# Another instruction order for an attention pipeline of sixteen batches, with the inverse square root of its layer norm moved from GpSimd to VectorE

## The chip, the cores and the metric

The kernel runs on one core of one Trainium2 chip. The metric is the device time of one execution in microseconds (us); lower is better. The kernel before was run three times: 4020.44, 4022.52 and 4024.32 us, median 4022.52.

A core has five engines that run side by side and meet only at semaphores. PE (TensorE) does matmuls and transposes and writes to PSUM. DVE (VectorE), ACT (ScalarE) and POOL (GpSimd) do element-wise work. SP (SyncE) issues the DMAs here. Each engine works through its own queue strictly in order, so an instruction that waits holds everything behind it on the same engine.

## What is computed

The input `x` is 16 batches of 512 tokens by 256 features. It is layer-normed (without weights), and two branches read the normed tensor: full attention with 16 heads of 16 and rotary embedding, and a stack of two local-attention and feed-forward layers. The result is the sum of `x` and both. Cut to the branch that the change touches:

```
xn  = layernorm(x)                                   # eps 1e-5, over 256 features
qkv = einsum('bld,ed->ble', xn, w_qkv)               # q, k, v: 16 heads of 16
q, k = rope(q), rope(k)
scores = einsum('blhd,bmhd->bhlm', q, k) * 16**-0.5
out = einsum('bhlm,bmhd->blhd', softmax(scores), v)
attn = einsum('bld,ed->ble', out, w_out)
return x + attn + ffn(xn)                            # ffn: two layers, in a phase of its own
```

## The kernel before

The program has two phases, one after the other. `full_attention_phase` computes `xn` and `x + attn` for every batch and stores them to HBM; `layers_phase` computes the two layers of the other branch from `xn` and adds them. The change lies in the first phase alone, which takes about the first 1155 of 4022 us.

The phase works batch by batch, with three batches in flight at once. The block of batch i holds three streams:

- **T** finishes batch i-1: the last group of four heads (group 3) and the output projection.
- **B** does the main part of batch i: scores and softmax of its 16 heads in four groups of four.
- **A** prepares batch i+1: load, layer norm, transposes, the Q, K and V projections, rotation, and the stacking of Q and K in SBUF.

Each stream consists of steps. One step has a part on several engines, and the table `order` spells out, for each engine, the order in which the parts of one block are issued. A word such as `B.M1,4,0` is a stream, a step and its indices. The steps that matter:

- `LX`, `LS`, `XR` (SP): load `x` to `xin`, store `xn`, load `x` again to `xr` for the final addition.
- `LN,0`, `LN,1`, `LN,2`: layer norm. Statistics on DVE, then `rstd` on POOL (seven small operations, lines 701 to 707), then the normalisation on DVE (line 630).
- `XT`: `xn` is transposed by PE (line 440), copied by ACT (line 542), and its low half formed by DVE (line 635).
- `PQ,0`, `PQ,1`: Q and K projection on PE (line 450), two products on DVE (lines 644 and 645), their sum on POOL (line 711).
- `SP,0`, `SP,1` (a step, not the engine SP): the high half by ACT (line 555), the low half by POOL (line 715).
- `ST,0` to `ST,7` (engine SP, line 740): three DMAs each copy these halves into `QT` (0 to 3) and `KT` (4 to 7). `M1,0,0` of the next block waits for all 24.
- `PV`: V projection (PE line 459, ACT line 549).
- `M1,h,u`: 32 tiles of scores per block for the row maxima: two matmuls on PE (line 469), one reduction of 128x1024 on DVE (line 650).
- `MM,g`: the maxima of a group are transposed by PE (line 478), copied by ACT (line 560) and written by two DMAs on SP into a row of `QT` (line 758). `M2,g,..` waits for them.
- `M2,g,kt,u`: 32 tiles of scores less the maximum (PE line 488) with the exponential on ACT (line 572). `MV,g,kt,u`: their product with V (PE line 497), copied out by ACT once per group (line 579). `MO,g`: transpose and division (PE 507, DVE 657 and 659).
- `MT`, `MP`: transposes and output projection (PE 514 and 523, ACT 584, DVE 666 and 674).

M1, M2, XT, PQ, PV, MT and MP tiles share **three PSUM slots** p0, p1, p2, each of 128x1024. The planner `PsumPlan` walks the PE order and gives each tile the slot used longest ago, so the slots go round in turn: a tile can be written only when the tile three before it in the PE order has been read out. MM, MV and MO share two smaller slots, o0 and o1.

The blocks of batches 0 to 14 hold an A stream (15 blocks); the loop `pairs` repeats two of them six times.

Of the kernel before, what the change touches and what calls it, by code (L numbers as in the profile page):

```python
# [292 lines left out]
def full_attention_phase(nc, counts, x, w_qkv, w_out, out, attn_res):  # L293
# [38 lines left out]
        "DVE": """B.M1,0,0 B.M1,0,1 A.LN,0 B.M1,1,0 B.M1,1,1 B.M1,2,0 B.M1,2,1 A.LN,2 B.M1,3,0 B.M1,3,1 B.M1,4,0 A.XT B.M1,4,1 B.M1,5,0
               T.MO,3 B.M1,5,1 A.PQ,0 T.MT A.PQ,1 B.M1,6,0 T.MP B.M1,6,1 B.M1,7,0 B.M1,7,1 B.M1,8,0 B.M1,8,1 B.M1,9,0 B.M1,9,1
               B.M1,10,0 B.M1,10,1 B.M1,11,0 B.M1,11,1 B.MO,0 B.M1,12,0 B.M1,12,1 B.M1,13,0 B.M1,13,1 B.M1,14,0 B.M1,14,1 B.M1,15,0
               B.M1,15,1 B.MO,1 B.MO,2""",
# [1230 lines left out]
```

## Time and profile before

| | before |
|---|---|
| median of three runs | 4022.52 us |
| the profiled execution's own time | 4024.32 us |
| its span | 4022.5 us |
| mean granted clock of PE | 0.954 |
| PE busy over the span | 3525.9 us (88%) |
| DVE busy over the span | 2649.0 us (66%) |
| ACT busy over the span | 2150.1 us (53%) |
| POOL busy over the span | 1524.5 us (38%) |

The trace shows one execution. A row of the timeline gives the start in us from the beginning of the span, the duration from the start of the first to the end of the last instruction that it merges, the engine, the line of the kernel, the operation, the tile written and the tiles read, and the count; in brackets, how long the engine stood idle before it and what ended that. PE rows overlap, since matmuls are pipelined; the distance between starts is the pace. The granted clock of PE is a fraction of 2.4 GHz: 1.00 is the full clock, 0.50 is 1.2 GHz.

### The profile page before, as it was taken

How to read it: one execution, taken by the hardware profiler on the slowest of the kernel's cores; microseconds unless marked ns; L12 is line 12 of the kernel's file. 1: busy time of each engine (PE TensorE's matmuls, PEld its weight loads, DVE VectorE, ACT ScalarE, POOL GpSimd, SP SyncE). 2: the span in 40 equal slices, each digit the busy share in tenths (PEclk: the TensorE clock that was granted, in tenths of full speed). 3: DMA queues.
4: the chain of work that ended last, by engine and by line, in shares of the span. 5: the costliest groups of instructions: out<-in, count | busy, mean ns of one | idle time of the engine just before them, and what ended most of it. 6: DMA issues, size and time to landing. Idle time of an engine off the chain costs nothing.

```text
span 4022.5 us, 74042 instructions
## 1 busy us (share of the span) xinstructions
PE 3525.9 (88%) x26976; PEld 2106.8 (52%) x26976; DVE 2649.0 (66%) x4194; ACT 2150.1 (53%) x2586; POOL 1524.5 (38%) x1584
## 2 busy tenths in 40 slices
PE   2888888888866899999999999758999999999999
PEld 1223323232224566766667666526666676667666
DVE  4778778787744677666766675355667666776664
ACT  0656565656533455556555555333555555555554
POOL 1111112121014355554455454234444554555443
PEclk7999999999977899999999999878999999999999
DMA  2222222322120000110011001200100110001101
GB/s 55 49 58 57 53 58 53 67 46 64 38 76 6 22 25 23 34 35 25 23 34 33 27 23 29 79 16 9 36 25 23 34 34 26 23 23 34 36 19 35
DMA packets 157747, 147.50 MB, mean 37 GB/s; under 512 B 11676, under 2 KB 156112, under 8 KB 157648
## 3 DMA queue, kind: packets, MB, share of 16 engines
q1 hardware_dynamic: 157648, 146.17, 13.6%
q8 instruction: 64, 1.05, 0.1%
q14 instruction: 35, 0.29, 0.0%
HBM read 78.79 MB, written 33.55 MB: 28 GB/s over the span
## 4 chain that ended last, share of the span: by engine, by line
issue 36%; POOL 25%; PE 7%; DVE 2%; POOLq 1%; ACT 0%; DMA 0%; DVEq 0%; SPq 0%; ACTq 0%
POOL f_u L1424 6%; POOL f_u L1429 6%; POOL f_hT_l L1440 4%; POOL f_Pl L1448 3%; POOL f_xb L1456 2%; POOL f_Pl L1450 2%; PE f_p L978 1%; PE f_p L1059 1%; PE f_p L1078 1%; POOL f_mark_l L1445 1%; POOL f_qst L1434 1%; PE f_p L1100 1%; DVE f_negm L1310 0%; PE f_p L1004 0%; POOLq L1444 0%
## 5 line engine op out<-in xcount | busy, mean ns | idle before, releaser
L650 DVE TENSOR_REDUCE m_negm<-m_p 128x2 f16<-128x1024 f32 x512 | 608.7, 1222 | 169.9 <-PE m_p L469 168.1
L572 ACT ACTIVATE m_Pr<-m_p 128x1024 f32<-128x1024 f32 x512 | 500.5, 1020 | 163.7 <-PE m_p L488 159.3
L1424 POOL TENSOR_TENSOR f_u<-f_u,f_bt 128x1024 f32<-128x1024 f32 x128 | 302.1, 2360 | 612.4 <-DVE f_bt L1282 612.4
L1059 PE MATMUL f_p<-f_vl,f_Pl 128*128 128x65 f32 x3584 | 430.2, 280 | 16.4 <-POOL f_Pl L1450 16.4
L1059 PEld LDWEIGHTS f_p<-f_vl,f_Pl 128*128 128x128 f32 x3584 | 418.5, 196 | 27.6 <-issue 26.7
L1181 ACT ACTIVATE f_Pl<-f_p 128x896 f32<-128x896 f32 x256 | 220.4, 914 | 329.3 <-PE f_p L1045 219.9
L1440 POOL TENSOR_TENSOR f_hT_l<-f_hp,f_hT_h 128x512 f16<-128x512 f32 x192 | 222.0, 1156 | 409.3 <-ACT f_hp L1204 408.1
L978 PE MATMUL f_p<-f_wq_h,f_xT_h 128*128 128x512 f16 x768 | 296.5, 386 | 75.3 <-DVE f_mark_x L1268 47.3
L497 PE MATMUL m_o<-m_Pr,m_vm 128*32 128x512 f32 x2048 | 341.4, 645 | 12.9 <-ACT m_Pr L572 12.9
L1196 ACT ACTIVATE f_G<-f_p,f_bias 128x512 f32<-128x512 f32 x192 | 131.4, 685 | 347.6 <-PE f_p L1100 347.6
L1310 DVE TENSOR_REDUCE f_negm<-f_p 128x4 bf16<-128x1024 f32 x256 | 295.9, 1223 | 15.4 <-PE f_p L1011 15.4
L1100 PE MATMUL f_p<-f_xhT_h,f_w_h 128*128 128x512 f16 (+1 forms) x768 | 295.0, 384 | 6.9 <-DVE f_mark_h L1376 4.9
L978 PE MATMUL f_p<-f_wq_l,f_xT_h 128*128 128x512 f16 x768 | 294.9, 384 | 0.0
L978 PE MATMUL f_p<-f_wq_h,f_xT_l 128*128 128x512 f16 x768 | 294.4, 383 | 0.0
L1100 PE MATMUL f_p<-f_xhT_h,f_w_l 128*128 128x512 f16 (+1 forms) x768 | 294.1, 383 | 0.0
L1100 PE MATMUL f_p<-f_xhT_l,f_w_h 128*128 128x512 f16 (+1 forms) x768 | 293.4, 382 | 0.0
L1429 POOL TENSOR_TENSOR f_u<-f_u,f_rn 128x1024 f32<-128x1024 f32 x128 | 243.2, 1900 | 87.4 <-DVE f_mark_v L1300 87.4
L469 PE MATMUL m_p<-m_KT,m_QT 48*128 48x512 f16 x1024 | 192.4, 398 | 80.6 <-DMA m_KT<-m_lo 31.4
L1273 DVE TENSOR_REDUCE f_ss<-f_sq 128x16 f32<-128x1024 f32 x128 | 156.1, 1219 | 153.5 <-ACT f_sq L1145 153.5
L1321 DVE RECIPROCAL f_rden<-f_p 128x8 f32<-128x8 f32 x128 | 26.6, 208 | 334.9 <-PE f_p L1059 334.9
L488 PE MATMUL m_p<-m_QT,m_KT 49*128 49x512 f16 x1024 | 192.1, 391 | 61.7 <-DVE m_negm L650 35.7
L1383 DVE SCALAR_TENSOR_TENSOR f_hp<-f_p,f_bias,f_G 128x512 f32<-128x512 f32 x192 | 141.2, 747 | 151.0 <-ACT f_G L1196 97.5
(222 smaller groups left out, 7839.8 us busy)
## 6 DMA issues: line engine op xcount, KB each, us to landing
f_xs<-out SPq DMA_DIRECT2D x32, 512.0 KB, 4.8
f_xr<-out SPq DMA_DIRECT2D x32, 512.0 KB, 4.4
f_xh<-attn_res SPq DMA_DIRECT2D x32, 512.0 KB, 3.9
out<-f_xb SPq DMA_DIRECT2D x32, 512.0 KB, 3.2
m_xin<-in_L_attn_x SPq DMA_DIRECT2D x16, 512.0 KB, 3.9
out<-m_xn SPq DMA_DIRECT2D x16, 512.0 KB, 3.0
m_QT<-m_hi SPq DMA_DIRECT2D x128, 64.0 KB
m_KT<-m_hi SPq DMA_DIRECT2D x128, 64.0 KB
```

The source lines that it names most:

```text
L469: mm = pe.matmul(psum[w.slot("M1", h, u)][:, e * T:(e + 1) * T], QT[I.par][e * S:e * S + KR, pr, t * P:(t + 1) * P], KT[I.par][e * S:e * S ...
L497: mm = pe.matmul(psum[w.slot("MV", g)][j * VW:(j + 1) * VW, :], vm[I.par][:, kt, g * HG + j, :], Pr[kt % 2][:, j, :], start=(kt == 0), sto ...
L572: act.activation(Pr[kt % 2][:, 2 * u:2 * u + 2, :].rearrange("p h t -> p (h t)"), psum[w.slot("M2", g, kt, u)][:, :], ACT.Exp).then_inc(*w ...
L650: dve.tensor_reduce(negm[:, t, pr // 2, :, pr % 2], psum[w.slot("M1", h, u)][:, :].rearrange("p (a k) -> p a k", a=2), AX.X, ALU.max, nega ...
L978: mm = pe.matmul(psum[w.slot(key, t)][:, i * INNER:(i + 1) * INNER], a_[:, c, at], b_[:, c, n0:n0 + INNER], start=(c == 0 and k == 0), sto ...
L1059: mm = pe.matmul(psum[w.slot("PV", hp)][:, e * T + t * (DH + 1):e * T + (t + 1) * (DH + 1)], Pl[h % 4][:, at * W:(at + 1) * W], vl[:, j, h ...
L1100: mm = pe.matmul(psum[w.slot("W1", f)][0:rows(f), g * T:(g + 1) * T], a_[:, c, hidden(g, f)], b_[:, c, :], start=(c == 0 and k == 0), stop ...
L1181: act.activation(Pl[h % 4][:], psum[w.slot("L2", h)][:, 0:NK], ACT.Exp, scale=1 / KBOOST)\
L1310: dve.tensor_reduce(negm[:, :, h], psum[w.slot("L1", h)][:, :].rearrange("p (n k) -> p n k", n=NT), AX.X, ALU.max, negate=True).then_inc(* ...
L1424: pool.tensor_tensor(u[t][:], u[t][:], bt[:], ALU.add).then_inc(*bt_used.up(I))
L1429: pool.tensor_tensor(u[t][:].rearrange("p (h d) -> p h d", d=DH), u[t][:].rearrange("p (h d) -> p h d", d=DH), rn[:, t, :].unsqueeze(2).to ...
L1440: pool.tensor_tensor(hT_l[0:n, f, :], hp_[f % 2][0:n, :], hT_h[0:n, f, :], ALU.subtract).then_inc(*hl_ready.up(I))
```

## The change

Three things are done at once in the first phase.

First, the table `order` is replaced. The A stream moves from the first third of the block to its second half on every engine, and the interleaving of T and B on PE changes. On SP, `A.LX` moves behind `B.MM,0`, all stacking DMAs move behind `B.MM,2`, the last two stacking steps stand behind `B.MM,3`, and `A.LS` is last. `T.XR` is gone.

Second, `rstd` is computed on DVE by the function `rsqrt` (an initial guess from the bits, three Newton steps) instead of by POOL with a power and one Newton step.

Third, `xin` becomes two buffers, one per batch parity, and the final addition reads `xin` itself; the second load `XR` and the buffer `xr` are gone. Every `M1` and `M2` tile waits for `stacked` and `mrow_done`, where before only the first tile of a batch or group did. Two waits on `rden_late` are gone, on ACT ahead of `PV` and on SP ahead of `ST,0`.

```diff
     order = {
-        "PE": """T.M2,3,0,0 B.M1,0,0 B.M1,0,1 T.M2,3,0,1 T.M2,3,1,0 T.M2,3,1,1 T.MV,3,0,0 T.MV,3,0,1 B.M1,1,0 T.MV,3,1,0 T.MV,3,1,1
+        "PE": """T.M2,3,0,0 T.M2,3,0,1 T.M2,3,1,0 T.M2,3,1,1 T.MV,3,0,0 T.MV,3,0,1 B.M1,0,0 B.M1,0,1 T.MV,3,1,0 T.MV,3,1,1 T.M2,3,2,0
...
+               B.M2,1,1,0 B.M1,9,0 B.M1,9,1 A.XT B.M2,1,1,1 B.MV,1,0,0 B.MV,1,0,1 B.MO,0 B.M1,10,0 B.M1,10,1 A.PQ,0 A.PQ,1 B.M1,11,0
+               A.PV B.M1,11,1 B.M1,12,0 B.M1,12,1 B.MM,2 B.M2,1,2,0 B.M2,1,2,1 B.MV,1,1,0 B.MV,1,1,1 B.M2,1,3,0 B.M1,13,0 B.M2,1,3,1
+               B.M1,13,1 B.M1,14,0 B.MV,1,2,0 B.MV,1,2,1 B.MV,1,3,0 B.MV,1,3,1 B.M2,2,0,0 B.M2,2,0,1 B.M1,14,1 B.M1,15,0 B.MO,1
+               B.M2,2,1,0 B.M2,2,1,1 B.MV,2,0,0 B.MV,2,0,1 B.M1,15,1 B.M2,2,2,0 B.M2,2,2,1 B.MV,2,1,0 B.MV,2,1,1 B.M2,2,3,0
+               B.M2,2,3,1 B.MM,3 B.MV,2,2,0 B.MV,2,2,1 B.MV,2,3,0 B.MV,2,3,1 B.MO,2""",
...
-        "POOL": """A.LN,1 A.PQ,0 A.PQ,1 A.SP,0 A.SP,1""",
-        "SP": """A.LX T.XR A.LS B.MM,0 A.ST,0 A.ST,1 B.MM,1 A.ST,2 T.MP A.ST,3 A.ST,4 B.MM,2 A.ST,5 A.ST,6 A.ST,7 B.MM,3""",
+        "POOL": """A.PQ,0 A.PQ,1 A.SP,0 A.SP,1""",
+        "SP": """B.MM,0 A.LX T.MP B.MM,1 B.MM,2 A.ST,0 A.ST,1 A.ST,2 A.ST,3 A.ST,4 A.ST,5 B.MM,3 A.ST,6 A.ST,7 A.LS""",
     }
...
-        xin, xr = sb("xin", [P, NT, D], F32), sb("xr", [P, NT, D], F32)
+        xin = [sb(f"xin{p}", [P, NT, D], F32) for p in range(2)]
...
             def m1(I, h, u):
-                if h == u == 0:
-                    pe.wait_ge(*stacked.at(I, stacked.per))
+                pe.wait_ge(*stacked.at(I, stacked.per))
                 pe.wait_ge(*w.is_free("M1", h, u))
...
             def m2(I, g, kt, u):
-                if kt == u == 0:
-                    pe.wait_ge(*mrow_done.at(I, 32 * (g + 1)))
+                pe.wait_ge(*mrow_done.at(I, 32 * (g + 1)))
...
             def pv(I):
-                if I.id not in ("A_0", "A_1"):
-                    act.wait_ge(*rden_late.before(I, 2))
                 act.wait_ge(*w.is_full("PV"))
...
-                (ln_statistics, None, ln_apply)[part](I, link)
+                (ln_statistics, ln_rsqrt, ln_apply)[part](I, link)
...
+            def ln_rsqrt(I, link):
+                link(dve.tensor_scalar(var[:], mv[:, :, 1], EPS, None, ALU.add))
+                rsqrt(dve, link, var[:], rstd[:], tmp[:])
...
-                dve.wait_ge(*xr_loaded.at(I, 16))
                 dve.scalar_tensor_tensor(res[:].rearrange("p t d -> p (t d)"), psum[w.slot("MP")][:, :], 1 / WSCALE,
-                                         xr[:].rearrange("p t d -> p (t d)"), ALU.mult, ALU.add)\
+                                         xin[I.par][:].rearrange("p t d -> p (t d)"), ALU.mult, ALU.add)\
                     .then_inc(*w.frees("MP"))
...
-                if k == 0 and I.id not in ("A_0", "A_1"):
-                    hold(rden_late.before(I, 2))
                 hold(lo_ready.at(I, i + 1))
...
             def lx(I):
-                if not I.first:
-                    hold(xn_ready.before(I, 1))
-                sp.dma_start(xin[:], x_v[I.b]).then_inc(*x_loaded.up(I, 16))
-
-            def xr_(I):
-                hold(res_ready.at(I, 0))
-                sp.dma_start(xr[:], x_v[I.b]).then_inc(*xr_loaded.up(I, 16))
+                if I.id not in ("A_0", "A_1"):
+                    hold(res_ready.before(I, 2))
+                sp.dma_start(xin[I.par][:], x_v[I.b]).then_inc(*x_loaded.up(I, 16))
```

Two places show what the new table does to the queues. On SP, the end of a block reads as follows before: the last five stacking steps (`m_KT1`, `m_QT1`), the DMAs of `MM,3` (`m_mT`), then the loads of the next block.

```order
L740 DMA m_KT1<-m_lo1 8x8x512
L279 REGISTER_ALU
L758 DMA m_QT0<-m_mT 1x2x512 x2
L740 DMA m_KT1<-m_hi1 8x8x512 x2
L740 DMA m_KT1<-m_lo1 8x8x512
L740 DMA m_KT1<-m_hi1 8x8x512 x2
L740 DMA m_KT1<-m_lo1 8x8x512
L740 DMA m_KT1<-m_hi1 8x8x512 x2
L740 DMA m_KT1<-m_lo1 8x8x512
L279 REGISTER_ALU
L758 DMA m_QT0<-m_mT 1x2x512 x2
```

And of the changed kernel, the same queue at the end of a block: steps `ST,5`, `MM,3`, `ST,6`, `ST,7` and the store of `xn`.

```order
L712 DMA m_KT1<-m_hi1 8x8x512 x2
L712 DMA m_KT1<-m_lo1 8x8x512
L279 REGISTER_ALU
L726 DMA m_QT0<-m_mT 1x2x512 x2
L712 DMA m_KT1<-m_hi1 8x8x512 x2
L712 DMA m_KT1<-m_lo1 8x8x512
L712 DMA m_KT1<-m_hi1 8x8x512 x2
L712 DMA m_KT1<-m_lo1 8x8x512
L279 ISA
L721 DMA out<-m_xn 128x4x256
```

Six stacking DMAs have moved from ahead of the DMAs of `MM,3` to behind them.

On DVE, the layer norm before stands in two pieces among the first reductions of a block, with POOL's part between them:

```order
L622 BN_AGGR m_mv<-m_stats 128x2 x4
L650 TENSOR_REDUCE m_negm<-m_p0 128x2
L650 TENSOR_REDUCE m_negm<-m_p2 128x2
L650 TENSOR_REDUCE m_negm<-m_p0 128x2
L650 TENSOR_REDUCE m_negm<-m_p2 128x2
L630 TENSOR_SCALAR m_xn<-m_xin,m_mv,m_rstd 128x256 x4
```

In the changed kernel it is one piece between the reduction of `M1,8,1` and that of `M1,9,0`; after `BN_STATS` and `BN_AGGR` come these, of which the Newton step of three rows is repeated three times:

```order
L619 TENSOR_SCALAR m_var<-m_mv 128x4
L241 TENSOR_SCALAR m_tmp<-m_var 128x4
L242 TENSOR_SCALAR m_rstd<-m_tmp 128x4
L244 TENSOR_TENSOR m_tmp<-m_rstd 128x4
L245 SCALAR_TENSOR_TENSOR m_tmp<-m_tmp,m_var 128x4
L246 SCALAR_TENSOR_TENSOR m_rstd<-m_tmp,m_rstd 128x4
...
L626 TENSOR_SCALAR m_xn<-m_xin1,m_mv,m_rstd 128x256 x4
L646 TENSOR_REDUCE m_negm<-m_p0 128x2
```

Twelve small operations have come onto DVE, each waiting for the one before, and the next reduction stands behind all of them.

## Rows read from the trace of the kernel before

**Rows 1.** Windows from one layer norm on DVE to the next.

```profile
core 0: us, PE busy (x) PEld busy (x) DVE busy (x) ACT busy (x) POOL busy (x), PEclk, DMA share, GB/s
...
346.42:410.23 63.81, 54.93 (x376) 19.39 (x376) 51.10 (x62) 39.86 (x46) 11.16 (x11) 0.99 0.26 59
...
673.83:737.98 64.15, 55.07 (x376) 19.64 (x376) 51.20 (x63) 40.38 (x47) 11.16 (x11) 0.99 0.25 57
...
sum 852.16, PE 733.64 PEld 254.35 DVE 664.88 ACT 522.39 POOL 145.14; mean PE 56.43 PEld 19.57 DVE 51.14 ACT 40.18 POOL 11.16
```

**Rows 2.** Timeline of PE, the block that starts at 670.83 us.

```profile
670.83 0.39 PE L488 MATMUL m_p<-m_QT,m_KT 49*128 49x512 f16 x2
...
674.29 1.06 PE L497 MATMUL m_o<-m_Pr,m_vm 128*32 128x512 f32 x8
...
697.70 0.39 PE L488 MATMUL m_p<-m_QT,m_KT 49*128 49x512 f16 x2
...
699.46 0.39 PE L469 MATMUL m_p<-m_KT,m_QT 48*128 48x512 f16 x2 [0.74 <-DVE m_res L674]
...
734.83 0.39 PE L488 MATMUL m_p<-m_QT,m_KT 49*128 49x512 f16 x2
...
738.66 1.93 PE L497 MATMUL m_o<-m_Pr,m_vm 128*32 128x512 f32 x8
```

**Rows 3.** Timeline of PE in another block: one step PQ.

```profile
427.19 0.38 PE L450 MATMUL m_p<-m_xT_h,m_wq_h 128*128 128x512 f16 x1 [0.16 <-DVE m_negm L650]
...
429.77 0.49 PE L514 MATMUL m_p<-m_identf,m_on 128*128 128x128 f32 x3
```

**Rows 4.** Timeline of DVE, the block of rows 2.

```profile
670.93 0.26 DVE L657 RECIPROCAL m_rden<-m_o 128x16 f32<-128x16 f32 x1 [4.65 <-PE m_o L507]
...
673.83 1.40 DVE L618 BATCH_NORM_STATS2 m_stats<-m_xin 128x6 f32<-128x256 f32 x4
...
675.36 0.28 DVE L622 BATCH_NORM_AGGREGATE m_mv<-m_stats 128x2 f32<-128x6 f32 x3
...
677.37 3.49 DVE L650 TENSOR_REDUCE m_negm<-m_p 128x2 f16<-128x1024 f32 x3 [0.42 <-PE m_p L469]
680.78 1.38 DVE L630 TENSOR_SCALAR m_xn<-m_xin,m_mv,m_rstd 128x256 f32<-128x256 f32 x4
...
691.39 1.22 DVE L644 TENSOR_TENSOR m_rc<-m_p,m_cos 128x1024 f32<-128x1024 f32 x1
...
699.89 1.23 DVE L650 TENSOR_REDUCE m_negm<-m_p 128x2 f16<-128x1024 f32 x1 [0.49 <-PE m_p L469]
```

**Rows 5.** Timeline of ACT: three exponentials in a run.

```profile
400.54 2.86 ACT L572 ACTIVATE m_Pr<-m_p 128x1024 f32<-128x1024 f32 x3 [0.19 <-PE m_p L488]
```

**Rows 6.** Timeline of POOL: PQ and SP of one batch.

```profile
435.90 2.36 POOL L711 TENSOR_TENSOR m_rc<-m_rc,m_rs 128x1024 f32<-128x1024 f32 x1 [1.04 <-DVE m_rs L645]
438.21 2.14 POOL L715 TENSOR_TENSOR m_lo<-m_rc,m_hi 128x1024 f16<-128x1024 f32 x1
```

**Rows 7.** Timeline of DVE in the second phase: the same function rsqrt, 128x4.

```profile
1935.30 1.02 DVE L244 TENSOR_TENSOR f_tmp<-f_rstd 128x4 f32<-128x4 f32 x1
...
1936.95 0.16 DVE L245 SCALAR_TENSOR_TENSOR f_tmp<-f_tmp,f_var 128x4 f32<-128x4 f32 x1
```

**Rows 8.** Timeline of SP's queue at the end of the block of rows 2.

```profile
721.71 1.37 SPq L740 DMA_DIRECT2D m_KT<-m_hi  x2
...
723.85 1.26 SPq L740 DMA_DIRECT2D m_KT<-m_hi  x2
...
725.88 1.26 SPq L740 DMA_DIRECT2D m_KT<-m_hi  x2
...
731.61 1.29 SPq L758 DMA_DIRECT2D m_QT<-m_mT  x2
```

**Rows 9.** Waits, 200:1200 us: who for whom, total us, times, longest.

```profile
PEld m_p L488 <- DMA m_QT<-m_mT: 12.7, 15, 0.9
```

**Rows 10.** Line 466, the wait for `stacked`: min/median/max ns on PE's queue.

```profile
L466 PEldq EVENT_SEMAPHORE  x10: 51/51/51, 51.4 to 1062.0; - x10
```

More of the change, by code:

```diff
@@ L332, in full_attention_phase @@
[L332 to L335, printed above, removed]
-        "POOL": """A.LN,1 A.PQ,0 A.PQ,1 A.SP,0 A.SP,1""",
@@ new lines, in full_attention_phase @@
+        "DVE": """B.M1,0,0 B.M1,0,1 B.M1,1,0 B.M1,1,1 B.M1,2,0 B.M1,2,1 B.M1,3,0 B.M1,3,1 T.MO,3 B.M1,4,0 B.M1,4,1 T.MT B.M1,5,0
+               B.M1,5,1 T.MP B.M1,6,0 B.M1,6,1 B.M1,7,0 B.M1,7,1 B.M1,8,0 B.M1,8,1 A.LN,0 A.LN,1 A.LN,2 B.M1,9,0 B.M1,9,1 A.XT B.MO,0
+               B.M1,10,0 B.M1,10,1 A.PQ,0 A.PQ,1 B.M1,11,0 B.M1,11,1 B.M1,12,0 B.M1,12,1 B.M1,13,0 B.M1,13,1 B.M1,14,0 B.M1,14,1
+               B.M1,15,0 B.M1,15,1 B.MO,1 B.MO,2""",
+        "POOL": """A.PQ,0 A.PQ,1 A.SP,0 A.SP,1""",
@@ L537, in _ @@
             act.wait_ge(const_done, 4)
[L538 removed]
+            act.wait_ge(ones_done, 2)
             def xt(I):
@@ L686, in _ @@
                 pool.memset(m[:], 1.0).then_inc(ones_done, 1)
-            for m, value in ((eps, EPS), (minus_half, -0.5), (one_half, 0.5), (three_halves, 1.5)):
-                pool.memset(m[:], value).then_inc(ones_done, 1)
-            pool.wait_ge(ones_done, 6)
-            def ln(I, part):
-                if part != 1:
-                    return
-                def link(ins):
-                    ins.then_inc(*rstd_link.up(I))
-                    pool.wait_ge(*rstd_link.now(I))
-                pool.wait_ge(*mv_ready.at(I, 1))
-                if not I.first:
-                    pool.wait_ge(*xn_ready.before(I, 1))
-                link(pool.tensor_tensor(var[:], mv[:, :, 1], eps[:], ALU.add))
-                link(pool.tensor_tensor(rstd[:], var[:], minus_half[:], ALU.pow))
-                link(pool.tensor_tensor(tmp[:], rstd[:], rstd[:], ALU.mult))
-                link(pool.tensor_tensor(tmp[:], tmp[:], var[:], ALU.mult))
-                link(pool.tensor_tensor(tmp[:], tmp[:], one_half[:], ALU.mult))
-                link(pool.tensor_tensor(tmp[:], three_halves[:], tmp[:], ALU.subtract))
-                pool.tensor_tensor(rstd[:], rstd[:], tmp[:], ALU.mult).then_inc(*rstd_ready.up(I))
             def pq(I, i):
@@ L715, in sp_ @@
                 pool.tensor_tensor(lo[i][:], rc[i][:], hi[i][:], ALU.subtract).then_inc(*lo_ready.up(I))
-            w.run({"LN": ln, "PQ": pq, "SP": sp_})
+            w.run({"PQ": pq, "SP": sp_})
         @block.sync
@@ L763, in mp @@
                 sp.dma_start(res_v[I.b], res[:]).then_inc(*res_stored.up(I, 16))
-            w.run({"LX": lx, "XR": xr_, "LS": ls, "ST": stack, "MM": mmax, "MP": mp})
+            w.run({"LX": lx, "LS": ls, "ST": stack, "MM": mmax, "MP": mp})
             end = Inst("after", 0, None)
```

41 lines of the change are left out of this document (15 added, 26 removed).

## The prediction

> **What bounds the kernel now.** I read the windows first [rows 1], one per block, cut at the layer norm on DVE. Thirteen blocks take 852.16 us, 65.55 us each. In a block PE is busy 56.43 us on average, DVE 51.14, ACT 40.18, POOL 11.16. No engine is full: a block is set by waits between PE, DVE and ACT that pass through the three PSUM slots, so its length depends on the order of the steps. Two of the shown windows have a granted clock of 0.99 and take 63.81 and 64.15 us; the other eleven take (852.16 - 127.96) / 11 = 65.84 us. The fall to half clock (there `MV` takes 1.93 us where it takes 1.06 at full clock [rows 2]) thus costs 1.9 us in the blocks that have it, and 1.6 us per block as a mean over all thirteen.
>
> The timelines give the durations. A tile M1 reaches DVE 0.43 us after PE starts it (699.46 and 699.89) [rows 2, 4]; reductions in a run follow each other every 1.14 us (3.49 for three whose last takes 1.23) and one alone takes 1.23 [rows 4]. Exponentials follow each other every 0.93 us [rows 5]. `MV` of one kt takes PE 1.0 us, a step PQ 2.6 us from its first matmul to the next step's (427.19 to 429.77) [rows 2, 3]. A pass of POOL over 128x1024 takes 2.36 or 2.14 us [rows 6]. Of a stacking step, SP spends 2.03 to 2.14 us on its three DMA issues, and the two of an `MM` take 1.29 us [rows 8]. Data are there at most 1.9 us after the last issue: `MM,3` ends its issues at 732.90, and the M2 that waits for it starts at 734.83 [rows 2, 8], where the DMA was the last thing awaited in 15 blocks [rows 9].
>
> **The change, walked through with these durations.** I count from the start of `T.M2,3,0,0` and give each tile of the new PE order the earliest start that its slot, its input and its engine's order allow. The same walk of the old order down to `B.M2,0,0,0` gives 26.1 us; the trace has 697.70 - 670.83 = 26.9 in a block with little half clock [rows 2]. So the walk is 0.8 us short there, and I add 0.8 to the new one.
>
> First stretch, 0 to 19.8 us. Four M2 tiles stand ahead of the first M1. They leave their slots at the pace of ACT, so `M1,0,0` starts at 2.95 instead of 0.2, and DVE, done with `MO,2` at 1.0, stands idle till 3.4. `MO,3` starts on PE at 12.1, `MT` at 13.6, `MP` at 17.1 and ends at 19.8. That the A stream is gone from here is why 19.8 stands against 26.9 before; its work has to come later.
>
> Second stretch, to 34.4 us. T and B alternate well till `MM,1` (26.1), and DVE ends the reduction of `M1,8,1` at 28.1. Now comes the layer norm in one piece. Statistics and aggregation take 1.9 us (673.83 to the end of the aggregation at 675.64), the normalisation 1.4 [rows 4]. Between them stand twelve small operations on DVE. The second phase runs the same function on the same shape: an operation of 0.16 us, one of 1.02 where it is disturbed [rows 7]. With the wait on its predecessor I take 0.25 each for 3.0 us; the bounds are 12 x 0.16 = 1.9 and 12 x 1.02 = 12.2 us, and the value is near the lower one because POOL has nothing to do at this place. DVE is through at 34.4. PE could fill `M1,9,0` at 32.5 and has it reduced from 34.4 on, 1.5 us later than without the layer norm: that is what moving rstd and gathering it costs. Before, POOL did it beside the reductions.
>
> By the Trainium skill, *VectorE: DVE Perf Modes*, section *The TRN2 errata*, a small operation of VectorE from SBUF costs 58 cycles plus one per element, about 0.065 us for four elements. That would make, as an estimate, 0.8 us for twelve and would take away most of the 1.5 us, some 20 us of the total; the trace has 0.16 us for one.
>
> Third stretch, 34.4 to 48.5 us, is set by DVE: `M1,9` (2.3), `XT` (1.4 with the wait for ACT), `MO,0` (0.65), `M1,10` (2.3), a wait of 0.4 for `PQ,0`, `PQ` (4.9), `M1,11` (2.3), together 14.2 us. ACT has only `XT`, one exponential, `SP,0` and `PV` in it, because `SP,0` stands ahead of `PV` and `MM,2` on ACT and waits for POOL's sum, which ends at 46.1.
>
> Fourth stretch, 48.9 to 67.6 us: twelve M2 tiles, one `SP`, one `MM` and one `OT` make 14 us for ACT, seven M1 tiles leave DVE half idle, and the last `MV`, `OT`, `MO,2` follow. `MM,3` has left ACT at 63.5; the next `T.M2,3,0,0` starts at 67.6. The old order's tail from `MM,3` is the same.
>
> The whole PE loop gives 67.6 us. The second loop runs through SP. POOL ends the first low half at 50.7 (`PQ,1`'s sum goes first, till 48.5). SP needs 8.2 us for `ST,0` to `ST,3` (59.2) and 4.1 for `ST,4` and `ST,5` (63.3), is then held by `MM,3` (63.5), issues it (64.9), `ST,6` and `ST,7` (69.1), and the data are there at 71.0. `M1,0,0` of the next block would start at 67.6 + 2.95 = 70.55 and so waits 0.5 us. The block is 68.1 us. SP has no slack left in this order, where before `ST,7` was issued by 727.9 (725.88 plus 2.0) and `M1,0,0` wanted after 734.83 [rows 2, 8].
>
> Three edits I cost at nothing. The load `XR` is gone, which nothing waited for. The 59 added waits per block on PE (31 for M1, 28 for M2) are passed ahead of the wait for the slot, so PE spends on them time in which it would wait anyway; if none were hidden, at the 0.051 us of such a wait [rows 10], they would cost 3 us a block, and that is in the upper end. `LX` now waits for `MP` (21.3) and lands by 26, ahead of 28.1; that cover is 2 us.
>
> Sum: 68.1 + 0.8 + 1.6 (half clock as before) = 70.5 us against 65.55, 4.95 us for each of 15 blocks, 74 us. On the profiled execution's 4024.3 us, 1.8 above the median shown, that is **4098 us**. Without the 0.8 and without SP's 0.5 it is 4078; with added waits half seen (1.5 us) 4121.
>
> **Rivals.**
>
> *SP or the clock makes it worse.* If POOL's sums or SP run late by 2 us or more, all of it lands on `M1,0,0`, since SP is the closed loop; or the sparse start of the block (PE waits for slots in most of the first 20 us) holds the half clock twice as long, 1.6 us more. Either gives 70.5 + 2 to 4, hence 4130 to 4160. For it: SP's queue is full from 50.9 to 69.1. Against: the trace shows every DMA issue at a steady 0.63 to 0.69.
>
> By the Trainium skill, *TensorE: Matmul & The Clock Gate*, section *What's actually happening*, the throttled clock is the default and activity releases it; that speaks for this rival, and one long fall in a block is what the windows show already.
>
> *Little changes.* The walk has errors of both signs over 75 tiles. Were its later part as much too long as its first part is short per us (3%, 2 us over 68), and SP no limit, the block would be 67.6 - 2 + 1.6 = 67.2 and the total 4049; a further 1.5 us, and it is no change, 4024.
>
> *Faster.* The clock is the mechanism here: the fall comes after `MO,2`, at the start of the block, where PE has few matmuls between waits. The new order puts four M2 in a row there and then alternates T and B. If that keeps the clock up, 1.6 us per block return; and DVE, idle 4.65 us ahead of each `MO,2` in both orders [rows 4] and about 14 us a block in all, would have to take the layer norm in its gaps. It decides if the block without half clock is under 65.5, that is, if the walk is 3.4 us too long; at 64.2 the total is 4024 - 15 x 1.35 = 4004. Against it: the gap of DVE lies at the block's end, not where the layer norm now stands.
>
> *The change does nothing to the limit*, because the phase is set by PE at 56 us busy: excluded by the two windows of 63.8 and 64.2 us with PE busy 55, which still hold 9 us of waits.
>
> **How the numbers follow.** Forecast (4050 to 4130) 0.63; worse 0.15; little to no loss (4032 to 4050) 0.08; within 0.2%, which is about what a measurement of this kernel can tell from no change (4014 to 4031), 0.06; faster 0.08. Slower is 0.63 + 0.15 + 0.08 = 0.86. The range is 4038 to 4152: it leaves out the faster and unchanged cases and a part of the worst.
>
> **What would show it.** Blocks of 69 to 72 us between two layer norms. DVE idle ahead of `M1,9,0`'s end but not between the first `BN_STATS` and the normalisation, 6 us apart. `M1,0,0` released by the DMA into `m_KT`, with SP issuing without a break over 18 us. ACT idle ahead of its step `SP,0` for several us, released by POOL. The second phase unchanged to the us. I am wrong if the blocks are below 67 us, if SP shows pauses ahead of `ST,6`, or if the granted clock in the blocks moves by more than 0.02.

## The result and the profile after

| | before | after |
|---|---|---|
| median of the runs, us | 4023.42 (4 runs) | 4159.8 (4158.6 to 4161.4, 4 runs) |
| ratio, 95% interval | 1 | 1.0342 [1.033, 1.0355] |
| span of the profiled execution, us | 4022.5 | 4159.9 |
| mean granted clock of PE | 0.954 | 0.946 |

The change costs 136 us. Slower was forecast, but by 74 us (4098), and 4159.8 lies outside the range of 4038 to 4152. All of the loss is in the first phase; the second, from its first instruction on DVE to the end, takes 2864 us where it took 2867. These are three of the windows of after, one per block, cut at the same layer norm as [rows 1], and their sum over fourteen blocks:

```profile
core 0: us, PE busy (x) PEld busy (x) DVE busy (x) ACT busy (x) POOL busy (x), PEclk, DMA share, GB/s
...
475.69:555.16 79.47, 63.99 (x384) 20.27 (x376) 53.34 (x74) 39.54 (x45) 8.93 (x4) 0.87 0.21 41
555.16:628.95 73.79, 59.83 (x380) 20.23 (x376) 53.13 (x74) 39.67 (x47) 8.92 (x4) 0.93 0.24 44
628.95:705.11 76.16, 60.11 (x384) 19.96 (x376) 53.15 (x75) 39.54 (x45) 8.93 (x4) 0.93 0.22 42
...
sum 1053.85, PE 837.16 PEld 282.29 DVE 745.32 ACT 555.04 POOL 125.04; mean PE 59.80 PEld 20.16 DVE 53.24 ACT 39.65 POOL 8.93
```

A block takes 1053.85 / 14 = 75.3 us where it took 65.55 and where 70.5 was forecast. The same fourteen blocks take 917.28 us before, so they hold the whole loss (136.6 us). PE's busy time grew by 3.4 us with the same work: its clock is lower. Of the two blocks of each turn of the loop one is 2 to 6 us longer than the other.

The block of 73.79 us, one of the shorter ones, taken apart. First SP's queue, from the first stacking DMA to the store of `xn`:

```profile
577.73 0.68 SPq L712 DMA_DIRECT2D m_QT<-m_hi  x1
...
591.26 1.30 SPq L726 DMA_DIRECT2D m_QT<-m_mT  x2
592.68 1.37 SPq L712 DMA_DIRECT2D m_KT<-m_hi  x2
...
596.12 0.61 SPq L712 DMA_DIRECT2D m_KT<-m_lo  x1
597.01 0.40 SPq L721 DMA_DIRECT2D out<-m_xn  x1
```

Then PE at the block's end, where L483 is `M2` and L465 is `M1`:

```profile
597.70 1.46 PE L483 MATMUL m_p<-m_QT,m_KT 49*128 49x512 f16 x6 [2.19 <-DMA m_QT<-m_mT]
...
600.12 2.21 PE L492 MATMUL m_o<-m_Pr,m_vm 128*32 128x512 f32 x8
602.25 1.04 PE L465 MATMUL m_p<-m_KT,m_QT 48*128 48x512 f16 x4
```

The weight load of `M1,0,0` (PEld are TensorE's weight loads):

```profile
602.25 0.13 PEld L465 LDWEIGHTS m_p<-m_KT,m_QT 48*128 48x128 f16 x4 [1.66 <-DMA m_KT<-m_lo]
```

And the windows of 4 us over the same stretch:

```profile
578.00:582.00 4.00, 3.40 (x22) 0.79 (x22) 2.45 (x3) 2.95 (x4) 0.00 (x0) 0.77 0.34 66
582.00:586.00 4.00, 3.12 (x28) 1.06 (x20) 3.03 (x3) 2.43 (x4) 2.13 (x1) 1.00 0.57 68
586.00:590.00 4.00, 3.63 (x30) 0.67 (x26) 2.27 (x4) 3.77 (x4) 0.00 (x0) 1.00 0.58 69
590.00:594.00 4.00, 3.20 (x22) 0.62 (x20) 0.00 (x0) 2.40 (x3) 0.00 (x0) 1.00 0.58 69
594.00:598.00 4.00, 1.04 (x8) 0.63 (x8) 0.68 (x2) 0.60 (x1) 0.00 (x0) 0.86 0.57 74
598.00:602.00 4.00, 3.58 (x16) 0.66 (x12) 0.00 (x0) 3.59 (x4) 0.00 (x0) 0.50 0.75 175
```

SP issues the 24 stacking DMAs and `MM,3` in 19.0 us, as forecast (18.2). But the transfers don't keep up: from 582 to 598 the engines move a steady 68 to 74 GB/s, so 64 KB take about 0.95 us against SP's 0.68 per issue, and a backlog grows. The rows of `MM,3`, issued by 592.56, stand in it and land 5.1 us later (597.70) instead of 1.9 [rows 2, 8]. The last stacking DMA, issued by 596.73, lands 5.5 us later: the weight load of `M1,0,0` waits for it and starts at 602.25. Only the first of these waits stops PE: it stands idle for 2.19 us ahead of `M2`, while `M1,0,0` starts just as the `MV` ahead of it ends.

The stream does not start at that rate. These are the first two us in which it moves data and the two behind them, at the same pace of SP:

```profile
579.00:581.00 2.00, 1.40 (x10) 0.23 (x6) 1.45 (x2) 1.88 (x3) 0.00 (x0) 0.79 0.39 96
581.00:583.00 2.00, 2.00 (x18) 0.43 (x17) 2.00 (x2) 1.00 (x2) 0.92 (x1) 1.00 0.57 68
```

It moves 96 GB/s, as fast as SP issues, for about two us, and 68 from then on.

Three distances make the block:

| | forecast | after | e16 (below) |
|---|---|---|---|
| layer norm to first stacking DMA | 22.6 | 22.57 | 22.57 |
| first stacking DMA to `M1,0,0` | 20.3 | 24.5 | 20.7 |
| `M1,0,0` to layer norm (0.8 added to the walk) | 26.0 | 26.7 | 26.6 |

The forecast's three add up to 68.9; it put 1.6 for half clock on top. Of the 24.5 us, `M2` starts after 19.97 (forecast 16.9, e16 16.4) and `M1,0,0` 4.55 behind it (forecast 2.95, e16 4.33). So against e16 the stream costs 3.6 us by `M2`'s late start and 0.2 by `M1,0,0`'s own wait, and from `M2` to `M1,0,0` the walk was itself 1.4 short.

The waits from 200 to 1200 us (who for whom, total us, times, longest) say the same: where [rows 9] has 12.7 us for the rows of the maxima, after has these (DVE's row is idle time with nothing to wait for):

```profile
PEld m_p L483 <- DMA m_QT<-m_mT: 44.8, 31, 4.1
...
DVE m_negm L646 <- issue: 36.5, 4, 10.3
PE m_p L483 <- DMA m_QT<-m_mT: 36.0, 12, 3.8
...
PEld m_p L465 <- DMA m_KT<-m_lo: 20.7, 12, 2.1
...
PE m_p L465 <- DMA m_KT<-m_lo: 1.1, 4, 0.4
```

PE itself stands idle for 36.0 us ahead of `M2`, twelve times, 3.0 each, and for 1.1 us in all ahead of `M1`; the weight loads' waits run beside matmuls that are still going.

### The profile page after: what moved, and what is told of

It is laid out like the page before. It is cut to its first block, busy times and chain, and to the rows that moved or that the text cites. A ratio compares the mean times of both kernels' runs of the same rounds, so it can differ in the third digit from the quotient of the medians.

```text
span 4159.9 us, 74766 instructions
## 1 busy us (share of the span) xinstructions
PE 3578.2 (86%) x26976; PEld 2115.6 (51%) x26976; DVE 2682.2 (64%) x4386; ACT 2142.1 (51%) x2586; POOL 1476.1 (35%) x1468
## 4 chain that ended last, share of the span: by engine, by line
issue 35%; POOL 24%; PE 7%; DVE 2%; POOLq 1%; ACT 0%; DVEq 0%; ACTq 0%
POOL f_u L1392 6%; POOL f_u L1397 5%; POOL f_hT_l L1408 4%; POOL f_Pl L1416 3%; POOL f_xb L1424 2%; POOL f_Pl L1418 2%; PE f_p L946 1%; PE f_p L1027 1%; PE f_p L1068 1%; PE f_p L1046 1%; POOL f_mark_l L1413 1%; POOL f_qst L1402 1%; DVE f_negm L1278 0%; POOLq L1412 0%; PE f_p L963 0%
## 5 line engine op out<-in xcount | busy, mean ns | idle before, releaser
L685 POOL TENSOR_TENSOR m_rc<-m_rc,m_rs 128x1024 f32<-128x1024 f32 x32 | 75.5, 2358 | 979.1 <-DVE m_rs L641 977.6
L492 PE MATMUL m_o<-m_Pr,m_vm 128*32 128x512 f32 x2048 | 369.7, 678 | 17.3 <-ACT m_Pr L565 16.8
L465 PE MATMUL m_p<-m_KT,m_QT 48*128 48x512 f16 x1024 | 204.7, 414 | 114.7 <-ACT m_Pr L565 40.4
L483 PE MATMUL m_p<-m_QT,m_KT 49*128 49x512 f16 x1024 | 192.6, 415 | 93.6 <-DMA m_QT<-m_mT 43.0
L1289 DVE RECIPROCAL f_rden<-f_p 128x8 f32<-128x8 f32 x128 | 26.6, 208 | 336.0 <-PE f_p L1027 336.0
```

The costliest lines, as they stand in the source:

```text
L465: mm = pe.matmul(psum[w.slot("M1", h, u)][:, e * T:(e + 1) * T], QT[I.par][e * S:e * S + KR, pr, t * P:(t + 1) * P], KT[I.par][e * S:e * S ...
L492: mm = pe.matmul(psum[w.slot("MV", g)][j * VW:(j + 1) * VW, :], vm[I.par][:, kt, g * HG + j, :], Pr[kt % 2][:, j, :], start=(kt == 0), sto ...
```

## The experiments

Each variant ran in turn with before on one chip; spans of blocks are means over the windows between two layer norms. In e1, e2, e13 and e16 wrong or missing values stand in `QT` and `KT`, so these show what the time is made of and are no usable kernels.

### Is it the stacking transfers?

**e1, e2, e5.** Each stacking DMA copies an eighth; in after (e1), in before (e2). Buffers that are no longer written whole are filled ahead of the loop, by six memsets; e5 is after with these fills alone, the control of e1.

```
-  dma_start(dst[I.par][r0:r0 + HB, :, :],   src[i][e * S:(e + 1) * S, half, :])
+  dma_start(dst[I.par][r0:r0 + HB, 0:1, :], src[i][e * S:e * S + HB, half, :].unsqueeze(1))
```

> The changed kernel with each of the 24 stacking DMAs per batch moving 8 rows of 512 elements (8 KB) instead of 64 rows (64 KB); the rest of QT and KT is left at a constant, so the values are not the reference's. Queue order and the number of issues are unchanged. Theory D (the DMA engines carry the stacking data more slowly than SP issues it: 24 times about 0.95 us from the first issue, and MM,3's rows wait in the same rings): M2 of group 3 follows its DMA issue by 2 us instead of 5, M1 of the next batch starts 20 us after the first stacking issue instead of 24.5, a block takes 70 to 71 us instead of 75.3 and the whole about 4095. Theory S (SP's issue time of 0.68 us each is the limit, as in the prediction): no change, 4160. Theory P (the new PE order alone is slow, whatever the stacking): no change, 4160.

> The kernel before with the same cut of the stacking data (values are not the reference's). There the stacking has over 5 us of slack ahead of the next block. All theories: within 0.3% of before, 4023. If it gained more than 20 us, the stacking DMAs would slow the small DMAs of MM already before, and the gain of the first run would have to be read less this.

> The changed kernel with the six memsets ahead of the loop that the run with small stacking had, and nothing else: its control. The memsets cost a few us once and shift the position of DVE's loop in its instruction stream. Theory I (part of the loss is a stall of DVE's instruction fetch at the back edge of the loop, which depends on that position): DVE's idle time on issue falls from 36 us to near zero, total about 4135. Theory D alone (the stacking transfers carry everything beyond the walk): no change, 4160 to 4165.

e1: 4092.3, ratio 1.0181 [1.0164, 1.0198]. e2: 4025.0, 1.0008 [0.9999, 1.0018]. e5: 4168.9, 1.0367 [1.035, 1.0384]. Against its control the small stacking gives 77 us in the new order; in the old one it gives nothing. The same transfers were hidden before and set the block after. Blocks fall from 75.0 (e5) to 70.3 (e1), to the forecast 70.5. e5 missed its forecast of a gain from fewer instruction fetches: DVE's idle time with nothing to wait for (36.5 us above) is gone, yet only 0.3 us per block came back, less than the 13.4 us by which the fills delay the first block (116.63 against 103.26).

**e13.** After, the same 64 pieces per DMA, but 128 B each instead of 1 KB, with the fills.

```
-  dst[I.par][r0:r0 + HB, :, :]            src[i][e * S:(e + 1) * S, half, :]
+  dst[I.par][r0:r0 + HB, :, 0:T // 8]     src[i][e * S:(e + 1) * S, half, 0:T // 8]
```

> After, with six more fills of buffers ahead of the loop, and each stacking DMA still in 64 pieces, but each piece 64 elements (128 B) instead of 512 (1 KB): the first eighth of the tokens, the rest is left out. Its control with the same fills and full transfers took 4168.9; the one with 8 pieces of 1 KB per DMA, the same bytes as here, took 4092.3. Theory A, the bytes are what the eight engines take their time for: SP's issue is the limit again, 4090 to 4105. Theory B, each piece costs about the same whatever its length (0.95 us for 64 pieces on 8 engines is 0.12 us a piece): nothing comes back, 4155 to 4170.

4097.5, 1.0189 [1.0169, 1.0208]: as e1. The number of pieces is not the cost, the bytes are.

**e16.** After, the same bytes in the same pieces, into 16 rows of 4 heads.

```
-  r0 = e * S + part * DH + half * HB
-  dst[I.par][r0:r0 + HB, :, :]
+  r0 = e * S + part * DH
+  dst[I.par][r0:r0 + DH, 4 * half:4 * half + 4, :]
```

> After, with each stacking DMA writing 16 rows of 4 heads instead of 8 rows of 8 heads: the same 24 DMAs of 64 KB in 64 pieces of 1 KB, the same bytes of QT and KT covered, but the values land in other rows than the scores want, so the scores are of mixed heads. Theory A, a transfer runs on as many of the 16 engines as it has rows, eight in after (DMA share 0.57 at 69 GB/s): with sixteen it takes about 0.5 us, less than SP's 0.68 per issue, the share rises towards 0.8 and the total falls to the level of the small transfers, 4088 to 4105. Theory B, the rate of about 69 GB/s is set by the pieces or the bytes and not by the number of engines: the total stays at 4150 to 4165.

4088.7, 1.0169 [1.0152, 1.0186], 71 us less than after, with no byte left out; the rows are the wrong ones, and the scores are of mixed heads. Blocks take 70.5. Its windows over the stacking, and PE's rows of the block's end:

```profile
544.00:548.00 4.00, 3.06 (x22) 0.99 (x22) 2.73 (x3) 3.51 (x5) 0.23 (x1) 1.00 0.29 98
548.00:552.00 4.00, 3.14 (x28) 0.78 (x30) 1.32 (x3) 3.33 (x5) 0.00 (x0) 1.00 0.31 100
```

```profile
555.27 0.82 PE L483 MATMUL m_p<-m_QT,m_KT 49*128 49x512 f16 x6
...
559.60 0.61 PE L465 MATMUL m_p<-m_KT,m_QT 48*128 48x512 f16 x2
```

`M2` runs right behind `MO,2` with no wait on a DMA, and `M1,0,0` starts 20.7 us after the first stacking DMA (538.91), with no wait on a DMA either. The rate, 98 to 100 GB/s, is now SP's issue of 64 KB every 0.65 us. The time came out as theory A had it, the share did not: it was to rise to 0.8 and fell to 0.29. A transfer thus costs 0.95 x 0.57 x 16 = 8.7 us of engine time with 8 rows and 0.65 x 0.29 x 16 = 3.0 with 16. Twice the engines would leave that product as it is. So each engine was slower, too, with 8 rows, but not from the start: at 96 GB/s and 0.39 a transfer costs 4.2 (0.68 us, times 0.39 x 16). It is a run of 8-row transfers at SP's pace that slows. e16 changes the number of engines and the number of destination rows at once, so it does not tell whether the engines or what 8 rows can take in set the 69 GB/s; that stays open.

The share itself is near what the Trainium skill, *DMA: Bandwidth & Descriptors*, section *Why a DMA increments its semaphore by 16 and not by 1*, leads one to expect: a DMA uses the largest number of engines up to 16 that divides the outermost dimension of both sides, here 8 rows, so 8 of 16, a share of 0.50. The trace has 0.57 or 0.58, somewhat more; no run here shows the number of engines by itself.

### What closes the loop of a block?

**e10.** After, POOL forms the first low half ahead of `PQ,1`'s sum, and `ST,0` stands ahead of `MM,2`.

```
-  "POOL": """A.PQ,0 A.PQ,1 A.SP,0 A.SP,1"""
+  "POOL": """A.PQ,0 A.SP,0 A.PQ,1 A.SP,1"""
-  "SP": """... B.MM,1 B.MM,2 A.ST,0 A.ST,1 ...
+  "SP": """... B.MM,1 A.ST,0 B.MM,2 A.ST,1 ...
```

> After, with POOL forming the first low half ahead of PQ,1's sum (SP,0 before PQ,1 on POOL) and ST,0 on SP ahead of MM,2. The same 24 transfers, but the stream starts some 2 us earlier. Theory A, that the backlog of stacking transfers closes the loop of a block: each us of earlier start is a us less per block, 1.3 to 2 us, total 4130 to 4140. Rival, that the block is set by PE, DVE and ACT and the wait for the transfers only lies beside it: 4155 to 4165; or that the stream is then held by the later ST,1 to ST,3 (POOL's second sum does not feed them) or by PQ,1's slower sum and low half for KT: then less than 0.7 us per block comes back, 4150 to 4160.

4147.8 (4137 to 4155), 1.0319 [1.0302, 1.0337]. In the profiled run blocks take 73.7 instead of 75.3, in the range forecast, but that was the fastest of four; by the median 12 us came back, 0.8 us per block, between the ranges of the two theories, and the interval touches that of after. In the profiled run the first stacking DMA comes 21.0 us after the layer norm instead of 22.57, and `M1,0,0` 46.1 instead of 47.1: an earlier stream seems to shorten the block, by less than it is moved.

**e14, e15.** The two DMAs of each `MM` are issued by ACT behind its own copy, in a queue of their own; e15 has e10's order on POOL besides.

```
+  act.wait_ge(*w.is_drained("MM", g))
+  for e in range(2):
+      act.dma_start(QT[I.par][e * S + KR:e * S + KR + 1, ...], mT[...]).then_inc(*mrow_done.up(I, 16))
```

> After, with the two DMAs of each MM step issued by ACT right behind its own copy instead of by SP, so that they stand in another queue than the stacking. ACT gets a wait on itself and 1.3 us of issues four times a block, beside 20 us of idle time there; SP loses the same. Theory A, the rows of MM,3 are late because they stand behind the stacking DMAs in SP's queue, while the stacking's own landing holds M1,0,0: the wait of M2 for these rows (2.2 us in the block looked at, 80 us in all waits between 200 and 1200 us) is gone, and M1,0,0 still waits for the DMA into KT, longer than before; the block gets shorter by 0 to 1.5 us, total 4137 to 4160. Theory B, the rows are late since all queues share the engines: the wait stays and ACT's issues cost 1 to 2 us per block, 4165 to 4190.

> The kernel with the row maxima on ACT's queue, and besides the first low half formed earlier: on POOL, SP,0 ahead of PQ,1's sum; SP has only stacking steps from there to the end of the block. If the landing of the stacking is what closes the loop, this adds what the earlier start alone gave (12 us) and what the freed place on SP gives, total 4115 to 4135. If the loop is closed by MM,3's rows, whose wait the other queue has removed, the start adds little: within 5 us of the kernel before it in this list.

e14: 4225.5, 1.0507 [1.0483, 1.0531]. e15: 4217.9, 1.0484 [1.0467, 1.0502]. Theory B, and worse than it had it. ACT's queue and PE in e14:

```profile
615.31 1.37 ACTq L557 DMA_DIRECT2D m_QT<-m_mT  x2
```

```profile
625.15 1.46 PE L483 MATMUL m_p<-m_QT,m_KT 49*128 49x512 f16 x6 [3.81 <-DMA m_QT<-m_mT]
```

The rows, issued by 616.68, are there 8.5 us later, against 5.1 in SP's queue. `M1,0,0` no longer waits for a DMA; `M2` does, and longer. The queue table of two windows, 616:622 and 622:624, shows when ACT's queue (q10) moved its packets:

```profile
q1 hardware_dynamic: 724, 0.68, 69.4%
...
q1 hardware_dynamic: 157, 0.14, 55.6%
q10 hardware_dynamic: 8, 0.00, 1.3%
```

None moved from 616 to 622. A second queue was no way past this backlog: by the Trainium skill, same page, section *Issuing engines are not separate DMA queues*, DMAs of all issuers run on the same 16 engines and interleave. The trace agrees in that the rows on ACT's queue did not go past SP's stream. That they came later than from SP's own queue may be since SP, without `MM,3`, had by then issued 22 of the 24 instead of 18, four more at 0.95 us each; this is argued, not shown. ACT's own issues cost time besides: its next exponential starts 1.6 us behind its copy (614.70 + 0.59 to 616.87), where in after it follows at once. e15's gain of 8 us over e14 lies in the spread of the two.

**e9.** After, `A.LS` stands ahead of `MM,2` instead of behind `ST,7`.

> After, with the store of xn (512 KB) moved on SP from the end of the block, right behind the last stacking DMA, to ahead of MM,2, some 25 us earlier. Theory A, that the stacking transfers themselves (24 of 64 KB at about 0.95 us each on half of the DMA engines) set the landing and that a large store issued behind the last of them shares the engines and delays it: about 1 us per block comes back, total 4135 to 4150, and the wait of M1,0,0 for the DMA into KT falls. Theory B, that what stands behind in the rings delays nothing ahead of it: within 5 us of after, 4155 to 4165.

4154.8 (4146 to 4161), 1.0323 [1.0306, 1.0341]: the interval overlaps that of after. At most a few us, and between the two theories.

### What do the other parts of the change cost?

**e3, e7, e12.** Before with the new table alone: rstd on POOL, one `xin`, `XR` kept. The table has no place for `XR`. In e3 it stands behind `A.LX`, in e7 at the head of the block, both with `A.LS` behind `ST,7`; in e12 it is `B.XR` behind `MP`, and `A.LS` is ahead of `MM,2`.

```
e3   "SP": """B.MM,0 A.LX T.XR T.MP B.MM,1 B.MM,2 A.ST,0 ... A.ST,7 A.LS"""
e7   "SP": """T.XR B.MM,0 A.LX T.MP B.MM,1 B.MM,2 A.ST,0 ... A.ST,7 A.LS"""
e12  "SP": """B.MM,0 A.LX T.MP B.XR B.MM,1 A.LS B.MM,2 A.ST,0 ... A.ST,7"""
```

> The kernel before with the new order table alone: rstd stays on POOL (the normalisation on DVE follows the statistics directly and waits for POOL, 2.9 us against 2.5 for the chain on DVE), the second load XR stays (issued ahead of MP's store), no added waits. Theory D and theory P: the order carries the loss, 4150 to 4165. If rsqrt on DVE or the added waits carried it: below 4100.

> The kernel before with the new order table alone, now with the second load XR first in SP's block, so that it lands over 15 us ahead of its use; in the run before it, DVE stood 4.2 us a block for it. rstd on POOL, no added waits. If the order with the stacking transfers is the main cause: 4125 to 4150. The block's fetch stalls should be absent.

> Before with the new table alone (rstd still on POOL, one xin, second load of x kept), but the load into xr issued right behind MP's store and the store of xn ahead of MM,2, so that no 512 KB transfer stands beside the stacking or the block's end. The two order-only kernels so far, with these transfers at the block's edge, took 4225 and 4244. Theory A, large transfers behind the stacking delay its landing, and nothing else is wrong with the order alone: 4130 to 4165, at or a little below after. Rival, that POOL's inverse root in the new place (DVE waits 3.2 us for it in the earlier one) costs most of the difference: 4190 to 4220.

e3: 4244.2, 1.0555 [1.0537, 1.0573]. e7: 4225.5, 1.0502 [1.0484, 1.0519]. e12: 4158.6, 1.0344 [1.0327, 1.0361]. The first two missed by 75 us and more. In e3 the final addition waits for the late load; DVE's row:

```profile
575.27 1.23 DVE L674 SCALAR_TENSOR_TENSOR m_res<-m_p,m_xr 128x1024 f32<-128x1024 f32 x1 [4.20 <-DMA m_xr<-in_L_attn_x]
```

In e7 that wait is gone, but 512 KB of store and 512 KB of load stand behind the stacking at the block's edge, and `M1,0,0` comes 27.15 us after the first stacking DMA (599.82 to 626.97). With both moved away (e12) it is 25.85 (577.59 to 603.44) and the time is that of after to a us. So the table, with `A.LS` moved and without the other parts of the change, brings a loss as large as that of after. Store and load together at the block's edge cost 67 us more (e7 against e12), where the store of `xn` alone costs next to nothing in after (e9); the load alone was not run. Of the 4.9 us by which e7's block is longer, the landing explains 1.3; the rest was not taken apart.

**e4, e6.** Before with rstd on DVE, `LN,1` right behind `LN,0`; e6 with the six fills besides, which shift the rest of DVE's program by six instructions.

> The kernel before with rstd computed on DVE directly behind the statistics, twelve operations of about 0.2 us in the first part of the block, all else unchanged. DVE is ready 2.4 us later for M1,1,0 and has idle time of 1 to 1.5 us at that place. Expected: at most +1.5 us a block, 4023 to 4046; 4035 as the middle. A theory in which rsqrt carries the loss: over 4080.

> The kernel before with rsqrt on DVE, as in the run that took 4068, and the same six memsets ahead of the loop. Theory I: the DVE idle time on issue (36.7 us in six places of 7 us) goes away, total 4025 to 4035. Against it, if the chain of small operations itself costs the 45 us: no change, 4065 to 4070.

e4: 4067.9, 1.0115 [1.0098, 1.0132], missed. e6: 4039.1, 1.0042 [1.0025, 1.0059]. In e4 every second block takes about 73 us, with DVE idle for 7 us ahead of a reduction and nothing to wait for:

```profile
774.21 2.36 DVE L652 TENSOR_REDUCE m_negm<-m_p 128x2 f16<-128x1024 f32 x2 [7.14 <-issue]
```

The queue table of the page (packets, MB, share) has for `q14 instruction` 35 packets in before, and in e4

```profile
q14 instruction: 61, 0.50, 0.0%
```

In e6 it has 37, the long blocks are gone (its total is above the expected 4025 to 4035 by the fills' 13 us), and a block takes 65.9 us against e4's 68.8 and 65.5 before. The fills themselves start the first block 13 us later, as in e5. So the twelve operations cost 0.4 us a block in the old order, and what went with the six instructions 2.9; by the idle time and the packets that is DVE waiting for its own code. By the Trainium skill, *Runtime: NRT & Kernel Launch*, section *Instruction fetch mechanics*, a taken branch to code outside the loaded window forces a fetch before work goes on; the trace agrees in place (once per turn of the loop) and in the packets. It moved with six instructions ahead of the loop, and no rule of this case tells beforehand where it falls.

**e11.** After, the waits for `stacked` and `mrow_done` on the first tile only, as before.

> After, with the waits for the stacking and for the row of maxima back on the first tile of a batch and of a group only, so 59 fewer waits per block on PE's weight-load queue. If these waits are hidden as the prediction had it: within 6 us of after, 4154 to 4166. If they cost their 0.05 us each: 3 us per block, 4115. If they cost by the instruction code that they add (more refills of PE's instruction buffer, with stalls of up to 4.9 us in after at the loop's branch): the longer second blocks shrink by 1 to 3 us, total 4140 to 4152, with fewer instruction packets in the profile.

4150.5 (4147 to 4155), 1.0323 [1.0306, 1.0341], `q8 instruction` 64 packets, as before, instead of 92; but the long second blocks stay (73 and 77 to 79 in turn). 9 us at most, intervals overlapping: 0.6 us per block, nearer to nothing than to 3.

**e8.** Before, one DMA per `MM` for both rows.

> The kernel before with the two row DMAs of each MM joined into one over two partitions 64 apart. The last thing that the first M2 of a block waits for is the second of the two; it would be issued 0.65 us sooner. At the block's start the wait for it is 0.9 us, so up to 0.6 us in 15 blocks, 9 us: 4012 to 4018. If a DMA over two such partitions lands later, or the transposes of MO set the start anyway: 4021, no change.

4020.6, 0.9996 [0.9987, 1.0006]: no change, its second case. `M2` still starts right behind the transposes of `MO,2` (734.35 and 734.95), as it does in before, so the rows of `MM,3` had slack in the old order.

## Why the prediction was wrong, point by point

*The failed step* is the sentence "SP needs 8.2 us for `ST,0` to `ST,3` ... and the data are there at 71.0". It sized the stacking by SP's issues and put 1.9 us behind the last; that landing was read at a place of the old order where the queue was empty. Measured are 5.1 us for the rows of `MM,3` and 5.5 for the last stacking DMA, and 24.5 us from the first issue to `M1,0,0` instead of 20.3. Nor did the walk let `M2` wait at all: the rows were to be there at 66.8, ahead of 67.6, and it is `M2` that stands. The 4.2 us, times 15, come to 63 where the forecast is short by 62, but that fits too well: the block shown is 1.5 us shorter than the mean, and 0.4 of the 4.2 is there in e16, too. The measure of the step is e16, which takes back 71 us, 4.7 per block. Without the late landing (e16) the total is 65 us above before; the walk without SP's 0.5 gives (67.6 + 0.8 + 1.6 - 65.55) x 15 = 67. That last agreement is of two smaller misses: e16's blocks mostly have a clock of 0.98 to 1.00, so half clock costs less than 1.6, and some of its blocks are 3 us longer than the others.

The trace of before had what was needed. Its SP queue begins the stacking of the same block here:

```profile
701.76 0.68 SPq L740 DMA_DIRECT2D m_QT<-m_hi  x1
```

and ends it at 727.8 [rows 8]: 24 x 64 KB, 1.57 MB, over 26 us, and `M1,0,0` wants them 7 us later. Packed into the 18.2 us of the new order they need 86 GB/s. The text never asked whether such transfers get that; they get 69. Where SP issued nine in a row in the old order, the trace of before had the rate, too:

```profile
726.00:730.00 4.00, 3.98 (x30) 0.96 (x30) 3.09 (x5) 3.80 (x5) 0.00 (x0) 1.00 0.57 66
```

*The rival "SP or the clock makes it worse"* (0.15) had the place nearly right: it is the block's edge behind SP's stream, though `M2` more than `M1,0,0`, and its 4130 to 4160 just holds the result. It had the cause of the lateness wrong: late sums or issues, and the steady issues that spoke against it were indeed steady. Its other half, the clock, did fall.

*The walk of the PE order* held: 22.57 us for the part from the layer norm to the first stacking DMA (22.6), 26.7 for the part from `M1,0,0` to the layer norm (26.0). From `M2` to `M1,0,0` it was short: 2.95 against 4.33 in e16, where no transfer holds either.

*The layer norm in one piece.* 12 operations at 0.25 were taken; DVE's rows, the first two and the last:

```profile
630.80 0.17 DVE L619 TENSOR_SCALAR m_var<-m_mv 128x4 f32<-128x4 f32 x1
631.00 0.17 DVE L241 TENSOR_SCALAR m_tmp<-m_var 128x4 int32<-128x4 int32 x1
...
632.99 0.16 DVE L246 SCALAR_TENSOR_TENSOR m_rstd<-m_tmp,m_rstd 128x4 f32<-128x4 f32 x1
633.28 1.38 DVE L626 TENSOR_SCALAR m_xn<-m_xin,m_mv,m_rstd 128x256 f32<-128x256 f32 x4
```

The pitch is 0.20 and the piece 2.5 us instead of 3.0. The 58 cycles, 0.065 us, of the Trainium skill's *VectorE: DVE Perf Modes*, section *The TRN2 errata*, that the prediction weighed are not borne out; the fixed term of about 150 cycles that the same section reports as measured, about 0.16 us at its 0.96 GHz as an estimate, is what the rows have. In e12, with POOL in the middle, DVE goes from aggregation to normalisation in 3.0 us, so moving rstd brings at most 0.5 us a block in this order, and the two totals are the same.

*The clock.* "As before" missed. PE's granted clock in a block is 0.87 to 0.96, 0.93 as a mean over the windows, against 0.95 to 0.99 and a mean of 0.97 before (the rows between the shown ones taken in), beyond the 0.02 that the prediction named. There are mostly two falls a block, in the one shown around 578 (0.77 in the window shown), and at the block's end, where PE did 1 us of work from 594 to 598 and got 0.50 from 598 to 602. The second one goes with the wait for the rows: in e16, without it, most blocks have 0.98 to 1.00, and of the 4.7 us per block that e16 takes back 2.2 are PE's busy time (59.80 to 57.64). No run holds the clock fixed, so what the wait and the clock each cost is not separated. By the Trainium skill, *TensorE: Matmul & The Clock Gate*, section *What's actually happening*, activity releases the throttle; the trace agrees in direction, and the forecast gave that side 0.15 together with the late stream.

*Edits costed at nothing.* Nothing shows a price for dropping `XR`: e12 keeps it and takes the time of after. Added waits: at most 0.6 us per block (e11). `LX` held. Not costed at all was the fetching of code: e4 shows what it can cost. In after the blocks differ by turns, and DVE stands idle for 9 us at its code in four of the long ones, but the mean does not hang on that: e5 is free of it and takes 75.0 per block, and e12, with before's 35 packets, has nearly even blocks (74.6 to 76.5, mean 75.4). Why after's blocks alternate stays open.

*What would show it* was half right: the weight load of `M1,0,0` released by the DMA into `m_KT`, SP issuing without a break, ACT idle ahead of `SP,0` (8.5 us, released by POOL), the second phase as before but for 3 us. Blocks of 69 to 72 us are what e1, e13 and e16 have as a mean (70.3 to 70.5), not after.

## What to carry to other kernels

Before DMAs are packed closer, divide their bytes by the rate that this very shape keeps up over many in a row, not by the issue time; a landing time read with an empty queue holds only there. A small transfer that a critical wait hangs on (2 KB of maxima) paid for the backlog of the large ones here, on SP's queue and on ACT's. In a hand-written order the slack of each stream is a quantity of its own: e2 and e8 show that it was ample in the old one, and the new order spent it.

## What was not expected of the hardware

- 64 KB from 64 partitions into 8, many in a row, take 0.95 us at 69 GB/s and an engine share of 0.57, though the first two us of the run move 96 GB/s at 0.39; into 16 partitions they keep up with an issue every 0.65 us (98 to 100 GB/s) at a share of 0.29.
- 2 KB issued on ACT's queue behind such a stream on SP's take 8.5 us, and none of their packets moves in the first 5.
- Twelve more instructions on DVE in a loop cost 47 us in one position of the code and, less the 13 us of the fills that shifted it, 4 in another (e4, e6).
